# Swin block on one core: the last 64 channels transposed in pairs, values spread by transfers, pieces placed anew

## What was changed

The last 64 channels of tokens 196 to 391 of a unit are also loaded into partitions 64 to 127, so that one transpose carries the last 64 channels of two pairs of windows. xn holds the 64 channels of two pairs side by side, and on the way back, for x2, one transpose takes both; its eviction is then done in two halves on ACT and on DVE. x1 has no padding any more: the tiles of queries and keys are 392 columns wide instead of 400, and the values come out on 98 partitions instead of 113. VectorE copies the values densely into vs, and eight transfers for each unit, all issued on SyncE, spread them into vbd. The order of the pieces on every engine and the table of banks are new, and SyncE's program is unrolled over all units. The first load of proj_wt has three transfers more.

```diff
...
-        xn = [sb(f"xn{i}", [TP, PAIRS, C]) for i in range(2)]
-        x1 = [sb(f"x1_{p}", [128, NW, WP], F32R) for p in ("h", "l", "r")]
+        xn = [sb(f"xn{i}", [TP, 2, 2 * C]) for i in range(2)]
+        x1 = [sb(f"x1_{p}", [128, T], F32R) for p in ("h", "l", "r")]
-        vbd = sb("vbd", [128, NW, 3, WP])
+        vbd = sb("vbd", [128, 2, PAIRS, 3, WP])
+        vs = sb("vs", [TP, PAIRS, C])
...
+                for px, n, at in second_half(i):
+                    sp.dma_start(xt[CR:128, i, 1, at:at + n], xf[b, CM:C, px:px + n]).then_inc(s_x[i], 16)
...
+            def spread(u):
+                for c in range(2):
+                    sp.wait_ge(s_vs, nth(u, 2, c))
+                    if c == 0 and u > 0:
+                        sp.wait_ge(s_pe["o"], nth(u - 1, 1, 0))
+                    src = vs[:, 2 * c:2 * c + 2, :].rearrange("p j (a e d) -> p (j a) e d", a=3, e=2)
+                    dst = vbd[:, :, 2 * c:2 * c + 2, :, :].rearrange("p i j a d -> p i (j a) d")
+                    for wi in range(2):
+                        for e in range(2):
+                            sp.dma_start(dst[WP * e:WP * e + N, wi, :, DH * e:DH * e + DH],
+                                         src[N * wi:N * wi + N, :, e, :]).then_inc(s_vbd, 16)
             for i in range(AHEAD):
                 load(0, i)
-            image(0)
-            with sp.Fori(1, B - 1) as b:
-                image(b)
-            image(B - 1, following=False)
...
-            def to_tokens(u, k, it, j):
-                if j == 0:
-                    pe.wait_ge(s_x[k], (it + 1) * transfers(k))
-                c, at = j // 2, j % 2 * LN_PITCH["ln1"]
-                if j % 2 == 0:
-                    claim(u, [("ln1", c)])
-                for g in range(2):
-                    ps = bank("ln1", c)[0:TP, at + CM * g:at + CM * g + 128]
-                    last = nc.tensor.transpose(ps, xt[:, k, g, TP * j:TP * j + TP], ident[:, :])
-                if j % 2 == 1:
-                    last.then_inc(s_pe["ln1"], 1)
+            def to_tokens(u, k, it, c):
+                if c == 0:
+                    pe.wait_ge(s_x[k], (it + 1) * loads(k))
+                claim(u, [("ln1", c)])
+                for q in (2 * c, 2 * c + 1):
+                    at = TP * tokens_of(q)
+                    nc.tensor.transpose(bank("ln1", c)[0:TP, main_of(q)], xt[:, k, 0, at:at + TP], ident[:, :])
+                nc.tensor.transpose(bank("ln1", c)[0:TP, CM:2 * CM], xt[:, k, 1, TP * c:TP * c + TP], ident[:, :]).then_inc(s_pe["ln1"], 1)
...
             def x2_channels(u, g):
-                to_channels("x2", u, g, windows_by_row)
+                if g == 0:
+                    to_channels("x2", u, 0, windows_by_row)
+                    return
+                claim(u, [("x2", 1)])
+                pe.sem_inc(s_claim, 1)
+                for c in range(2):
+                    place = bank("x2", 1)[:, 0:T // 2].rearrange("p (a b d) -> p b a d", a=WIN, b=NW // 2)[:, 2 * c:2 * c + 2]
+                    last = nc.tensor.transpose(place, xn[1][:, c, CM:2 * CM], ident[0:TP, 0:TP])
+                last.then_inc(s_pe["x2"], 1)
...
             def qkv(u, tile):
                 c0, m = QKV_TILES[tile]
                 claim(u, [("qkv", tile)], (s_lo["x1"], 2, 1))
-                five(even(bank("qkv", tile)[0:m]), wq, c0, m, [p[:, :, 0:NE] for p in x1]).then_inc(s_pe["qkv"], 1)
+                five(bank("qkv", tile)[0:m, 0:T], wq, c0, m, [p[:, :] for p in x1]).then_inc(s_pe["qkv"], 1)
             def values(u, j):
                 c, cc = j // 2, j % 2
                 if cc == 0:
                     claim(u, [("vt", c)], (s_lo["x1"], 2, 1))
-                pairs = [p[:, 2 * j:2 * j + 2, :].rearrange("p w n -> p (w n)")[:, 0:KP] for p in x1]
-                last = five_tokens(bank("vt", c)[0:KP, cc * C:(cc + 1) * C], wq, pairs)
+                pairs = [p[:, TP * j:TP * j + TP] for p in x1]
+                last = five_tokens(bank("vt", c)[0:TP, cc * C:(cc + 1) * C], wq, pairs)
                 if cc == 1:
                     last.then_inc(s_pe["vt"], 1)
...
+                if name == "x2" and g == 1:
+                    for s in range(2):
+                        copy(x2_half(s, 0), x2_half_psum(s), s_hi["x2"])
+                    return
...
-            def v_blocks(u, c, e):
-                if e == 0:
-                    dve.wait_ge(s_pe["vt"], nth(u, 2, c))
-                src = bank("vt", c)[:, 0:2 * C].rearrange("p (j a d) -> p j a d", j=2, a=3)
-                dst = vbd[:, 4 * c:4 * c + 4, :, :].rearrange("p (j w) a d -> p w j a d", w=2)
-                for wi in range(2):
-                    last = nc.vector.tensor_copy(dst[WP * e:WP * e + N, wi, :, :, DH * e:DH * e + DH],
-                                                 src[WP * wi:WP * wi + N, :, :, DH * e:DH * e + DH])
-                last.then_inc(s_vbd, 1)
+            def v_out(u, c):
+                if not (isinstance(u, int) and u == 0):
+                    dve.wait_ge(s_vbd, nth(u - 1, VMOVES, VMOVES - 1))
+                dve.wait_ge(s_pe["vt"], nth(u, 2, c))
+                nc.vector.tensor_copy(vs[:, 2 * c:2 * c + 2, :], bank("vt", c)[0:TP, 0:2 * C].rearrange("p (j n) -> p j n", j=2)).then_inc(s_vs, 1)
...
```

More of the change, by code:

```diff
@@ L89 @@
 QK_COPIES = 10
+VMOVES = 16 * 8
 def nth(unit, per_unit, i):
@@ L113, in swin_block_program @@
         wq = [sb(f"wq_{p}", [128, NQ], F32R) for p in ("mh", "ml", "rh", "rl")]
-        wp = [sb(f"wp_{p}", [128, C], F32R) for p in ("mh", "ml", "rh", "rl")]
+        wp = [sb(f"wp_{p}", [128, CR + C], F32R) for p in ("mh", "ml", "rh", "rl")]
         w1 = [sb(f"w1_{p}", [128, NF], F32R) for p in ("mh", "ml", "rh", "rl")]
@@ L169, in swin_block_program @@
         psum = ctx.enter_context(nc.psum_tensor("psum", [128, 8, 512], F32))
-        HI_LO = {"x1": [p[:, :, 0:N].rearrange("p w (r c) -> p w r c", r=WIN) for p in x1]}
+        HI_LO = {"x1": [p.rearrange("p (a b d) -> p a b d", a=NW, b=WIN) for p in x1]}
         for name, parts in (("x2", x2), ("o", o)):
@@ L227, in runs, with second_half, loads @@
             return body + [(a - SHIFT, SHIFT, PB)]
+        def second_half(i):
+            cut_runs = [(px + max(0, T // 2 - at), n - max(0, T // 2 - at), max(0, at - T // 2)) for px, n, at in runs(i)]
+            return [r for r in cut_runs if r[1] > 0]
+        def loads(i):
+            return 16 * (2 * len(runs(i)) + len(second_half(i)))
         def transfers(i):
@@ L235, in in_row, with tokens_of, ln_chunk, main_of @@
             return ap[:, TP * j:TP * j + TP]
-        def ln_chunk(name, j):
-            at = j % 2 * LN_PITCH[name]
-            return bank(name, j // 2)[0:TP, at:at + C]
+        def tokens_of(q):
+            return q // 2 + 2 * (q % 2)
+        def ln_chunk(name, q):
+            return bank(name, q // 2)[0:TP, q % 2 * C:q % 2 * C + C]
+        def main_of(q):
+            return slice(0, CM) if q % 2 == 0 else slice(2 * CM, 3 * CM)
+        def rest_of(q):
+            return slice(CM, CM + CR) if q % 2 == 0 else slice(CM + CR, 2 * CM)
         def windows_by_row(ap, j):
@@ L285, in five, with five_tokens, x2_half, x2_half_psum @@
             return nc.tensor.matmul(ps, wrl[:, c0:c0 + m], xrr, start=False, stop=True)
-        def five_tokens(ps, w, act, last=None):
+        def five_tokens(ps, w, act, c0=0, last=None):
             wmh, wml, wrh, wrl = w
             xh, xl, xrr = act
[L291 to L295, removed]
+            nc.tensor.matmul(ps, xh, wmh[:, c0:c0 + C], start=True, stop=False)
+            nc.tensor.matmul(ps, xh, wml[:, c0:c0 + C], start=False, stop=False)
+            nc.tensor.matmul(ps, xl, wmh[:, c0:c0 + C], start=False, stop=False)
+            nc.tensor.matmul(ps, xrr, wrh[:, c0:c0 + C], start=False, stop=False)
+            return nc.tensor.matmul(ps, xrr if last is None else last, wrl[:, c0:c0 + C], start=False, stop=True)
+        def x2_half(s, r0):
+            return x2[2][r0:r0 + CR, :].rearrange("p (a b) -> p a b", a=WIN)[:, :, W // 2 * s:W // 2 * (s + 1)]
+        def x2_half_psum(s):
+            return bank("x2", 1)[CR * s:CR * (s + 1), 0:T // 2].rearrange("p (a b) -> p a b", a=WIN)
         block = ctx.enter_context(nc.Block())
@@ L343, in _ @@
                 sp.wait_ge(s_rawfree, n + 1)
[L344 to L355, removed]
+                for d0, c0, m in ([(0, CM, CR)] if n == 0 else []) + [(CR if n == 0 else 0, 0, cols)]:
+                    sp.dma_start(raw_m[:, d0:d0 + m], wt[0:CM, c0:c0 + m]).then_inc(s_raw[n + 1], 16)
+                    for h in range(2):
+                        sp.dma_start(raw_r[h * CR:(h + 1) * CR, d0:d0 + m], wt[CM:C, c0:c0 + m]).then_inc(s_raw[n + 1], 16)
+            def spread(u):
[9 more added lines that the diff above has]
+                                         src[N * wi:N * wi + N, :, e, :]).then_inc(s_vbd, 16)
             for i in range(AHEAD):
                 load(0, i)
-            image(0)
-            with sp.Fori(1, B - 1) as b:
```

(134 more changed lines are left out.)

202 lines of the change are left out of this document (64 added, 138 removed), and 12 rows, old and new, of the table BANK_USES.

## The computation

```python
def _L0_conv_ref(x, norm1_w, norm1_b, qkv_w, qkv_b, proj_w, proj_b, norm2_w, norm2_b, fc1_w, fc1_b, fc2_w, fc2_b):
    # WIN 7, HEADS 6, SHIFT 3; B, C, H, W = 16, 192, 56, 56
    shortcut = x
    xl = transpose(x, (0, 2, 3, 1))
    xl = _ln(xl, norm1_w, norm1_b)                       # over the 192 channels
    xl = roll(xl, shift=(-3, -3), axis=(1, 2))
    xw = windows of 7 x 7 tokens                         # (1024, 49, 192)
    q, k, v = (einsum('bnc,oc->bno', xw, qkv_w) + qkv_b).reshape(Bw, 49, 3, 6, 32)
    attn = softmax(einsum('bnhd,bmhd->bhnm', q, k) * 32 ** -0.5)
    out = einsum('bhnm,bmhd->bnhd', attn, v).reshape(Bw, 49, 192)
    out = einsum('bnc,oc->bno', out, proj_w) + proj_b
    xl = roll(back to images, shift=(3, 3), axis=(1, 2))
    xl = _ln(xl, norm2_w, norm2_b)
    h = gelu(einsum('bhwc,oc->bhwo', xl, fc1_w) + fc1_b)     # 768 wide
    h = einsum('bhwo,co->bhwc', h, fc2_w) + fc2_b
    return transpose(h, (0, 3, 1, 2)) + shortcut
```

## Baseline

| what | before |
|---|---|
| time, median of 3 runs (lowest to highest) | 3287.45 us (3286.07 to 3287.8) |
| the profiled execution: its own time, and its span | 3283.83 us, 3282.1 us |
| granted TensorE clock, mean of the span | 0.998 |
| PE busy | 3216.2 us, 98% |
| DVE busy | 2692.8 us, 82% |
| ACT busy | 2600.8 us, 79% |
| POOL busy | 961.1 us, 29% |
| chain that ended last, by engine | PE 97%, DVE 1%, SPq 1% |
| one step of the middle, o_h on ACT at 1505.01 and again at 1529.97 us | 24.96 us |
| DVE copies of values into vbd, 1024 of them | 358.9 us, 350 ns each |
| transfers of the main queue: packets, bytes, share of 16 engines | 128050, 79.32 MB, 9.7% |

### Its profile

How to read it: one execution, slowest core, us unless ns; L and a number is a source line. 1 busy time by engine, 2 the same in 40 slices (tenths; PEclk the granted TensorE clock), 3 DMA queues, 4 the chain that set the end, 5 groups by cost and what they waited for, 6 DMA issues and landing times.

```text
span 3282.1 us, 78823 instructions
## 1 busy us (share of the span) xinstructions
PE 3216.2 (98%) x28588; PEld 3112.1 (95%) x28588; DVE 2692.8 (82%) x7858; ACT 2600.8 (79%) x5118; POOL 961.1 (29%) x1288
## 2 busy tenths in 40 slices
PE   3999999999999999999999999999999999999998
PEld 3899999999999999999999999999999999999998
DVE  4888888888888888888888888888888888888886
ACT  1788888888888888888888888888888888888886
POOL 0223223322322332232233233223323322332332
PEclk9999999999999999999999999999999999999999
DMA  2000100110010011001001100100110110010000
GB/s 53 16 23 24 31 24 24 27 27 23 23 31 24 24 27 27 23 24 31 23 24 28 27 24 24 31 24 23 28 27 23 26 29 24 24 30 25 24 20 16
DMA packets 128406, 84.17 MB, mean 26 GB/s; under 512 B 70705, under 2 KB 127794, under 8 KB 128050
## 3 DMA queue, kind: packets, MB, share of 16 engines
q1 hardware_dynamic: 128050, 79.32, 9.7%
HBM read 40.71 MB, written 38.54 MB: 24 GB/s over the span
## 4 chain that ended last, share of the span: by engine, by line
PE 97%; DVE 1%; SPq 1%; ACT 0%; DMA 0%; issue 0%; POOL 0%; POOLq 0%; DVEq 0%; ACTq 0%
PE psum L495 8%; PE psum L281 7%; PE psum L282 6%; PE psum L285 6%; PE psum L283 6%; PE psum L284 6%; PE psum L474 5%; PE psum L437 5%; PE psum L465 4%; PE psum L454 4%; PE psum L455 4%; PE psum L466 4%; PE psum L456 4%; PE psum L480 4%; PE psum L291 4%; PE psum L417 3%
## 5 line engine op out<-in xcount | busy, mean ns | idle before, releaser
L1014 POOL TENSOR_TENSOR pr<-pr,rc 98x294 f32<-98x294 f32 x512 | 345.3, 685 | 1369.9 <-DVE rc L874 1365.8
L628 ACT ACTIVATE hh<-psum,b 128x392 fp32r<-128x392 f32 x768 | 452.6, 589 | 144.5 <-PE psum L285 142.8
L816 DVE TENSOR_SCALAR xn<-psum,mv,rs 98x192 f32<-98x192 f32 x1024 | 463.7, 464 | 76.4 <-POOL rs L1002 72.1
L631 ACT ACTIVATE hf<-psum,b 128x392 f32<-128x392 f32 x768 | 447.8, 583 | 0.0
L805 DVE BATCH_NORM_STATS2 st<-psum 98x6 f32<-98x192 f32 x1024 | 326.1, 349 | 83.5 <-PE psum L417 80.6
L838 DVE TENSOR_TENSOR hl<-hf,hh 128x392 fp32r<-128x392 f32 x640 | 357.5, 559 | 32.8 <-ACT hf L631 32.8
L883 DVE COPY vbd<-psum 49x192 f32<-49x192 f32 x1024 | 358.9, 350 | 18.8
L861 DVE TENSOR_REDUCE mx<-psum 98x6 f32<-98x294 f32 x512 | 235.2, 459 | 152.0 <-PE psum L475 151.9
L628 ACT ACT_TABLE_LOAD x127 | 162.9, 1283 | 169.0 <-PE psum L285 169.0
L465 PE MATMUL psum<-hl,w2h 128*128 128x392 f32 x768 | 283.3, 369 | 0.1
L454 PE MATMUL psum<-hh,w2h 128*128 128x392 f32 x768 | 282.0, 367 | 0.0
(11 more groups left out here) (133 smaller groups left out, 10060.1 us busy)
## 6 DMA issues: line engine op xcount, KB each, us to landing
xt<-in_x SPq DMA_DIRECT2D x112, 194.5 KB, 2.7
out<-xt SPq DMA_DIRECT2D x112, 194.5 KB, 1.9
xt<-in_x SPq DMA_DIRECT2D x112, 97.2 KB, 2.6
out<-xt SPq DMA_DIRECT2D x112, 97.2 KB, 2.2
xt<-in_x SPq DMA_DIRECT2D x128, 1.5 KB, 2.2
xt<-in_x SPq DMA_DIRECT2D x128, 0.8 KB, 2.0
out<-xt SPq DMA_DIRECT2D x128, 1.5 KB, 1.7
out<-xt SPq DMA_DIRECT2D x128, 0.8 KB, 1.7
```

Of the source, the lines that this page charges most:

```text
L628: nc.scalar.activation(hh[:, m % HB, :], bank("fc1", m)[:, 0:T], ACT.Gelu, bias=b1[:, m:m + 1]).then_inc(s_hh, 1)
L631: nc.scalar.activation(hf[:, m % HB, :], bank("fc1", m)[:, 0:T], ACT.Gelu, bias=b1[:, m:m + 1]).then_inc(s_gelu, 1)
L816: nc.vector.tensor_scalar(xn[ln][:, j, :], ln_chunk(("ln1", "ln2")[ln], j), mv[ln][:, j, 0:1], rs[ln][:, j:j + 1], ALU.subtract, ALU.mult) ...
```

## Measured

Run time went down by 2.6%.

The changed kernel takes 3201.34 us (median of 4 runs, 3201.0 to 3202.59) against 3286.76 us before: a ratio of 0.9741, 95% interval 0.9724 to 0.9757. It is faster by 85 us. The forecast was 3176 us, between 3155 and 3225.

What follows compares the result with a forecast made beforehand. TensorE was taken as the bound; its spared work summed to 0.9 us a unit, 116 us over 128 units, less 5 us allowed for small stalls, giving 3176 us from 3286.76, range 3155 to 3225.

Steps and rivals of the forecast that it cites:

- TensorE is the bound: Whole kernel: TensorE, 98% busy with 97% of the chain of waits, bounds it; only what TensorE is spared counts.
- The transposes: Layer norm 1: two of eight transposes go, 0.22 us a unit; x2's last 64 channels: two of four, 0.17 us.
- The widths: Fifteen query and key matmuls at 392 columns spare 0.2 us a unit; twenty value matmuls at 98 weight columns, 0.2 us.
- the switches: TensorE's new order: seven instead of nine float32r runs follow a float32 piece, 0.06 us each, 0.12 us a unit spared.
- the 5 us of small stalls: Allowance because ScalarE's order fits with only about 1 us to spare ahead of the scores and weighted sums.
- ScalarE does not pace: Four table loads a unit instead of two, 1.28 us each; busy 23.1 us a step against TensorE's about 24.05.
- the strongest way to a slower kernel: ScalarE keeps half its 5 us idle a step: step 25.7 us, time about 3380 us; slower overall had chance 0.05.
- The transfers are hidden: Spread transfers of the values have some 12 us between the values and their use and should be hidden.
- VectorE's relief: VectorE loses some 1.4 us of each step; given no share in the gain, as only TensorE's savings count.

## Looking back

### Why the prediction was right, and where it was too high

The kernel went from 3286.8 to 3201.3 us, a ratio of 0.9741 (0.9724 to 0.9757). The prediction was 3176 us with a range of 3155 to 3225: the direction, the mechanism and the range held, and the gain was forecast at 111 us where 85 us came.

**The main cause** is TensorE work taken out of a stream that hardly ever waits: fewer transposes, narrower matmuls. With all of that work put back, and everything else of the change left in, the kernel took 3290.8 us, 89 us more than the changed kernel and 5 us more than the kernel before. So the removed work brings 89 us, and the rest of the change, its order, banks, copies and transfers together, costs 5.

**TensorE is the bound.** The prediction counted only what TensorE itself is spared. Right. It was and is 98% busy with 97% of the chain of waits, and a transpose put back costs its full distance: four more in each of 128 units cost 48.3 us where 0.386 us x 128 = 49 us was worked out.

**The transposes**, four fewer per unit. Right: 0.39 us per unit predicted (0.22 + 0.17), 0.40 us in the trace, and 48 us in the run that made them twice.

**The widths.** Right in kind, too high in size. Predicted were 0.2 us a unit for the query and key matmuls, 392 columns instead of 400, and 0.2 us for the value matmuls, 98 weight columns instead of 113, 51 us in all. With the old transposes back the kernel took 3249.7 us, and with the old widths back as well 3290.8, a difference of 41 us. The query and key term was read from durations, 352 against 338 ns, but these hold latency as well, and the distances from start to start, 189.4 against 178.8 ns, are what the stream pays: 0.16 us instead of 0.2. By the distances the widths are 45 us (0.16 + 0.19 us a unit); the other 4 us went with a slightly slower pace of the other matmuls, whose cause is open (below). Of the 10.6 ns only 4 come from the eight columns; with 400 contiguous columns the distance was 182.8 ns. The pattern of 8 rows of 50 made up the rest of the distance, but in time it was worth only some 6 us: the old widths cost 35 us when read contiguously (on top of the changed kernel) and 41 us with the pattern (on top of the old transposes). For the values the distance fell from 99.2 to 89.6 ns with 192 moving columns in both, and it went back to 99 ns when only the weight columns of the values and the 400 contiguous columns were put back, so the number of weight columns sets their pace here. The Trainium skill says in "TensorE: Matmul & The Clock Gate", section "Step-by-step: what each phase is for", that loading weights takes time by their number of columns and not of rows. The trace agrees on the columns; the rows were 128 in all of these matmuls, so their part is not tested here.

**The step that failed: the switches.** The prediction took 0.06 us for each change from a float32 piece (transposes, scores) to float32r matmuls, from the 29 ns by which the mean of one line's matmuls lay above another's, on the reckoning that about half of that line's matmuls follow such a piece, and counted two changes fewer, so 0.12 us a unit or 15 us gained by the order. The count of changes was right, nine before and seven after, but of that line's six matmuls in a step only two follow a float32 piece, and their longer stay is in part given back. In the distances a change costs about 28 ns ahead of a 392-column matmul: the last float32 piece is followed after 28 ns instead of 85, and the first matmul is followed after 262 ns instead of 178. Ahead of a 192-column matmul it costs 1 to 6 ns. The new order has five instead of six of the dear kind, so it spares 0.03 us.

Against that it places the value matmuls of windows 4 to 7 right behind three short transposes with two waits in between. One of the two is on the bank's last reader on VectorE, whose semaphore comes just 40 ns before the last of the transposes starts, and it is an instruction of its own of 51 ns, which then stands in the open: a gap of 0.06 us in each unit. Ahead of the values of windows 0 to 3, also behind short transposes, only one wait stands, and there the last transpose is followed after 28 ns instead of 95. With the other of the two waits taken away, which was redundant, the weight load itself waits for VectorE, the 51 ns are gone, and the kernel took 3194.1 us, 7 us less. The fewer changes (4 us gained) and this wait (7 us lost) make 3 of the 5 us that the rest of the change cost; the last 2 us are of the size by which the pace of the 392-column matmuls differs with all old work back (177.9 against 177.4 ns). So the order, forecast at 15 us gained, cost 5 us with all that came with it: 20 us of shortfall. The widths are another 10 and the transposes 1 to 2, and the 5 us of small stalls that the prediction allowed did not come; together that is the 26 us between the forecast gain of 111 us and the measured 85.

**ScalarE does not pace.** The prediction had ScalarE load its tables four times a unit instead of twice and still keep ahead. Right. The four table loads came (505 of them, 1283 ns each) and it rose from 79% to 93% busy. With the softmax's exponential replaced by Gelu, so that no loads were needed, it was busy for 632 us less and the time was 3200.2 us, the same. The two loads added to each step sit wholly in time in which ScalarE had waited for TensorE. That ScalarE would keep part of its idle time on top and become the limit was the strongest way to a slower kernel in the prediction, and it did not come. The Trainium skill, in "ScalarE: Activation LUTs", section "What ACT_TABLE_LOAD costs", gives 1283 ns for the load, which the trace has to the nanosecond, and a drain of about 1380 ns beside it. No such drain shows here: an ACTIVATE ends at 1501.06 us, the load starts at 1501.08, lasts 1.28 us, and the next ACTIVATE starts at 1502.37. An estimate from the page's figure is 5.5 us for four drains in each step, on top of the 23.3 us that ScalarE was busy, and a step of 24.3 us could not have held them; the measurement decides.

```profile
1500.46 0.60 ACT L679 ACTIVATE hf<-psum,b 128x392 f32<-128x392 f32 x1
1501.08 1.28 ACT L688 ACT_TABLE_LOAD   x1
1502.37 0.46 ACT L688 ACTIVATE pr<-pr 98x294 f32<-98x294 f32 x1
```

(Timeline of ACT in the changed kernel: start us, length us, group.)

**The transfers are hidden.** The prediction gave the eight transfers that spread a unit's values no price. Right. The last of the eight spreading transfers of a unit is issued by 1504.5 us and its values are first used at 1517.7 us. With the transfers made for the first unit alone the time was 3202.2 us.

**VectorE's relief** of 192 us (2692.8 to 2501.2 us busy) was rightly given no share: before the change, too, the list of TensorE's waits had VectorE only a few times, 17 us in all, in the filling and the emptying of the pipeline.

**What stays open.** In a run of equals the 392-column matmuls follow one another after 178.7 ns instead of 177.4; without the query and key matmuls, which are new among them, it is 179.3. For the 60 whose shape did not change that is 0.07 to 0.08 us a unit, some 10 us. It is not the transfers (178.6 ns without them) and not ScalarE's loads (178.6 ns without them). With all the old work back under the new order it is 177.9 ns, so it comes mostly with the removed work and not with the order. What makes it was not found.

### What to carry to other kernels

Where one engine is 98% busy and the list of its waits holds only setup and fill, price a change by the distances from start to start of its instructions, not by their durations, and multiply; work on the other engines is free until one of them runs out of idle time, and even 93% busy can be free when its order keeps ahead. Reordering is not free on the bounding engine: look for pieces with two waits whose last semaphore comes close before them, and leave out a wait that the same engine has already passed. The list of waits does not show such a place; the distances do. When padding goes, the access pattern that it forced may be worth as much as its columns: price the two apart, and price them in whole-kernel time, as here a distance of 6.6 ns a matmul promised 13 us and brought some 6.

### What the runs showed of the hardware

- A float32r matmul of 392 columns read contiguously, with 128 weight columns, is followed after 177 to 179 ns, one of 400 contiguous columns after 182.8 ns, and one of 8 x 50 columns at a pitch of 64 after 189.4 ns.
- A wait beyond the first ahead of a matmul is a 51 ns instruction on TensorE's queue. Where its semaphore came 40 ns before the last of three short transposes started, it opened a gap of 0.06 us; among short transposes, with its semaphore 645 ns old, it opened none (83 ns from start to start). The Trainium skill, "Advanced Engine Details and Errata", section "Network/Comms", has 50 to 100 ns for reading a semaphore from a sequencer. The 51 ns of the trace lie at the lower end of that; that the read is what takes them is not shown.
- A float32 piece ahead of float32r matmuls costs 28 ns at 392 columns, and 1 to 6 ns at 192.
- Some 300,000 packets of 128 bytes inside SBUF, two thirds of all packets of the kernel, made no difference to the time or to TensorE's pace.
